# Sixteen heads and k placed from SBUF to SBUF, one bias sum moved on GpSimd, other clock products around the first layer norm

### Which function is being tuned?

```python
h = jnp.concatenate([state_space(x), txt], axis=1)        # (8, 320, 512)
# attention: 32 heads of q, 8 of k and v, 16 wide
xn = layernorm(h)
q, k = rope(xn @ Wq), rope(xn @ Wk)
scores = einsum('bhgqd,bhkd->bhgqk', q, k) / sqrt(16) + causal_mask
h = h + softmax(scores) @ (xn @ Wv) @ Wo
# feed-forward: rms norm, 8-bit rounding by each row's maximum, signs of the weights times their mean size
def bit_linear(x, w, b): return round_by_row(rms_norm(x)) @ (sign(w) * mean(abs(w))).T + b
h = h + bit_linear(gelu(bit_linear(layernorm(h), w1, b1)), w2, b2)
```

### What was edited?

The first layer norm gets other numbers of clock products (3 for 2 ahead of it, 11 for 8 within it, 3 new ones behind the transposes), and those at the start of the attention are gone. The columns of the projection weights are ordered so that a partition of `rope_parts` is pair * 8 + group, and the rope tables likewise. k, the first eight heads and the next eight go by DMA from `rope_parts` straight to their rows of `heads_k` and `heads_q`, in pieces of 64 partitions; ScalarE issues one third of those of k and of the first eight heads. Heads 8 to 15 are placed at the attention's start and waited for at its third group; the last sixteen heads still go through HBM, and are loaded behind the first group's rows of maxima. ScalarE makes 3, 1, 1 weight chunks ahead of the three units' parts instead of 2, 1, 2. GpSimd makes `hb` of tile 0 within tile 1's scales.

```diff
-    cos, sin = (np.tile(f(ang).astype(np.float32).T, (P // PAIRS, 1)) for f in (np.cos, np.sin))
+    cos, sin = (np.tile(np.repeat(f(ang).astype(np.float32).T, KV, axis=0), (2, 1)) for f in (np.cos, np.sin))
...
-    split = lambda w: np.ascontiguousarray(arr(w).reshape(KC, P, -1, PAIRS, 2).transpose(1, 0, 4, 2, 3).reshape(P, KC, 2, -1))
+    split = lambda w: np.ascontiguousarray(arr(w).reshape(KC, P, -1, KV, PAIRS, 2).transpose(1, 0, 5, 2, 4, 3).reshape(P, KC, 2, -1))
...
-        CLOCK, EARLY = 2, 24
+        CLOCK, EARLY = 3, 24
...
+        self.HIGH, self.LOW = ((0, DK), (0, 2 * DK), (0, 2 * DK)), ((2 * DK,), (DK,), (DK,))
+        self.PLACED = 6 * 16
...
-    def store_part(self, engine, u, part):
-
-        rows = self.scratch[u][:, part * DK:(part + 1) * DK, :].rearrange("h (c e) t -> h c (e t)", e=2)
-        engine.dma_start(rows, self.parts[0:self.rows[u], u, part].rearrange("p e t -> p (e t)")).then_inc(self.s_stored[u], 16)
-
-    def load(self, engine, u):
-
-        engine.wait_ge(self.s_stored[u], 32)
-        dst = self.k if u == 0 else self.q[:, (u - 1) * 16:u * 16]
-        rows = self.scratch[u].rearrange("h c t -> c h t")
-        both, high = (dst[DK:3 * DK], dst[0:DK]) if u == 0 else (dst[0:2 * DK], dst[2 * DK:3 * DK])
-        engine.dma_start(both, rows).then_inc(self.s_in[u], 16)
-        engine.dma_start(high, rows[0:DK]).then_inc(self.s_in[u], 16)
+    def place(self, engine, u, part, at, eight=0):
+
+        to, done = (self.k, self.s_in[0]) if u == 0 else (self.q, self.s_in[1] if eight else self.s_first)
+        rows = slice(eight * P // 2, (eight + 1) * P // 2)
+        for e in range(2):
+            row = at + e * PAIRS
+            engine.dma_start(to[row:row + PAIRS, eight * KV:(eight + 1) * KV, :], self.parts[rows, u, part, e, :]).then_inc(done, 16)
+
+    def store_part(self, engine, part):
+
+        rows = self.scratch[part].rearrange("e n c h t -> (n c h) e t")
+        engine.dma_start(rows, self.parts[:, 2, part]).then_inc(self.s_stored, 16)
+
+    def load(self, engine):
+
+        engine.wait_ge(self.s_stored, 32)
+        for n in range(2):
+            dst = self.q[:, (n + 2) * KV:(n + 3) * KV]
+            for at, parts in ((0, (0, 1)), (2 * DK, (0,))):
+                rows = self.scratch[parts[0]:parts[-1] + 1, :, n].rearrange("p e c h t -> (p e) c (h t)")
+                engine.dma_start(dst[at:at + DK * len(parts)].rearrange("r h t -> r (h t)"), rows).then_inc(self.s_in[2], 16)
...
-        CLOCK = 8
+        CLOCK = (11, 3)
...
-                    heads.store_part(sp, u, part)
-                if u == 1:
-                    heads.load(sp, 0)
-                    heads.load(sp, 1)
+                    if u < 2:
+                        heads.place(sp, u, part, (heads.LOW if part else heads.HIGH)[u][0])
+                    else:
+                        heads.store_part(sp, part)
...
+                if u < 2:
+                    act.wait_ge(s_hi, 2 * u + 2)
+                    act.wait_ge(heads.s_fill, 48)
+                    heads.place(act, u, 0, heads.HIGH[u][1])
...
-            for _ in range(CLOCK):
-                nc.tensor.matmul(psV[:, 0].rearrange("p g d -> p (g d)"), ident, consts[:, 0:KV * DK], start=True, stop=True)
+            keep_clock(CLOCK[0])
             for t, (t0, r) in enumerate(TILES):
...
+            keep_clock(CLOCK[1])
             pe.wait_ge(s_zout, KC)
...
-            heads.load(sp, 2)
+            for part in range(2):
+                for at in (heads.LOW if part else heads.HIGH)[1]:
+                    heads.place(sp, 1, part, at, eight=1)
             for g in range(KV):
...
+                if g == 0:
+
+                    heads.load(sp)
...
-            for _ in range(CLOCK):
-                nc.tensor.matmul(psM[0][:, :], consts[:, 0:P], consts[:, 0:512], start=True, stop=True)
-            pe.wait_ge(heads.s_in[0], 32)
-            pe.wait_ge(heads.s_in[1], 32)
+            pe.wait_ge(heads.s_in[0], heads.PLACED)
+            pe.wait_ge(heads.s_first, heads.PLACED)
...
+                if m == KV // 4:
+
+                    pe.wait_ge(heads.s_in[1], heads.PLACED)
                 if m == KV // 2:
 
-                    pe.wait_ge(heads.s_in[2], 32)
+                    pe.wait_ge(heads.s_in[2], 64)
...
-    DURING_PROJECTION, BEFORE_LAYERS = (2, 1, 2), 14
+    DURING_PROJECTION, BEFORE_LAYERS = (3, 1, 1), 14
...
+                if n == 1:
+                    pool.wait_ge(env["s_bias"], 64)
+                    tt(hb[:, 0, :], X[:, 0, :], b2[:, :], ALU.add).then_inc(s_hb, 1)
                 pool.wait_ge(s_az, n + 1)
...
-            pool.wait_ge(env["s_bias"], 64)
-            for n in range(NT - 1):
+            for n in range(1, NT - 1):
                 tt(hb[:, n, :], X[:, n, :], b2[:, :], ALU.add).then_inc(s_hb, 1)
```

More of the change, by code:

```diff
@@ L559, with __init__ @@
     ROWS = 3 * DK
-    def __init__(self, nc, sb, sem, k_rows, q_rows, padding):
+    def __init__(self, nc, sb, sem, scratch, padding):
         self.nc, self.padding = nc, padding
@@ L566, in __init__ @@
         self.s_in = [sem(f"s_heads_in{u}") for u in range(3)]
-        self.s_stored = [sem(f"s_parts_stored{u}") for u in range(3)]
-        self.rows = (KV * PAIRS, P, P)
-        self.scratch = [k_rows, q_rows[0:HEADS // 2], q_rows[HEADS // 2:HEADS]]
+        self.s_first, self.s_stored = sem("s_first_heads_in"), sem("s_parts_stored")
+        self.scratch = scratch
+        self.HIGH, self.LOW = ((0, DK), (0, 2 * DK), (0, 2 * DK)), ((2 * DK,), (DK,), (DK,))
+        self.PLACED = 6 * 16
     def fill(self, engine):
@@ L720, in _, with keep_clock @@
             pe.wait_ge(env["s_attn_w"], 64)
-            for _ in range(CLOCK):
-                nc.tensor.matmul(psV[:, 0].rearrange("p g d -> p (g d)"), ident, consts[:, 0:KV * DK], start=True, stop=True)
+            def keep_clock(times):
+                for _ in range(times):
+                    nc.tensor.matmul(psV[:, 0].rearrange("p g d -> p (g d)"), ident, consts[:, 0:KV * DK], start=True, stop=True)
+            keep_clock(CLOCK[0])
             for t, (t0, r) in enumerate(TILES):
@@ L810, in attention @@
                     tiles.append(("last", g // 2))
-        CLOCK = 3
         EVEN_WEIGHTED, ODD_WEIGHTED, ODD_PART, JOIN, IN_PLACE, INVERT, NORMALISE, PROJECT = 4, 0, 1, (1, 0), (1, 1), ((1, 2), (1, 3)), (1, 4), (0, 1, 2)
@@ L1654, in build @@
         env["loads_early"], env["loads_late"] = loads_early, loads_late
-        heads = Heads(nc, sb, sem, nc.dram_tensor("k_rows", (KV, 2 * DK, SEQ), BF16).ap(), nc.dram_tensor("q_rows", (HEADS, 2 * DK, SEQ), BF16).ap(), padding)
+        heads = Heads(nc, sb, sem, nc.dram_tensor("q_rows", (2, 2, 2, PAIRS, KV, SEQ), BF16).ap(), padding)
         state_space(nc, env, ssm, X, heads)
```

### What does the profiler show before the change?

One profiled execution on the slowest core, in us unless ns is written; L12 is line 12 of the kernel. 1 busy time (PEld: TensorE's weight loads), 2 busy tenths in 40 slices (PEclk: granted clock), 3 DMA queues, 4 the chain that ended last, 5 costly groups with the idle time before them and its releaser, 6 DMA issues. The chain is left out here.

```text
span 176.4 us, 3343 instructions; the slowest of 8 cores (175.3 to 176.4 us)
## 1 busy us (share of the span) xinstructions
PE 126.8 (72%) x1183; PEld 74.7 (42%) x1186; DVE 123.3 (70%) x301; ACT 118.4 (67%) x264; POOL 45.7 (26%) x141
## 2 busy tenths in 40 slices
PE   0000000397659899888899998989999899979891
PEld 0000000397648466744465554434343344424461
DVE  1999999999274475709996499472708867996721
ACT  3999998644351896789155698684964845988330
POOL 1000000000005000001156143262310358987830
PEclk9999999999996988888888888888888888888887
DMA  5899993000006998795034343048910000000002
GB/s 95 240 323 305 249 237 98 0 4 4 4 0 154 278 308 295 184 213 108 1 123 124 119 126 120 0 128 272 234 30 0 0 0 0 2 0 4 25 34 89
DMA packets 7743, 19.97 MB, mean 113 GB/s; under 512 B 880, under 2 KB 3888, under 8 KB 7248
## 3 DMA queue, kind: packets, MB, share of 16 engines
q1 hardware_dynamic: 6576, 15.58, 33.0%
q10 hardware_dynamic: 1152, 4.19, 8.0%
HBM read 18.25 MB, written 1.47 MB: 112 GB/s over the span
## 5 line engine op out<-in xcount | busy, mean ns | idle before, releaser
L535 PE MATMUL psK<-ssm_apart,ssm_v 128*32 128x32 f32 x384 | 11.9, 274 | 35.5 <-ACT ssm_apart L289 35.5
L1041 DVE TENSOR_REDUCE mx<-psP 128x2 f32<-128x512 f32 (+2 forms) x40 | 22.9, 604 | 12.3 <-PE psP L863 7.1
L535 PEld LDWEIGHTS psK<-ssm_apart,ssm_v 128*32 128x32 f32 x384 | 11.6, 192 | 35.7 <-issue 35.7
L1008 ACT ACTIVATE prob<-psS 128x512 f32<-128x512 f32 x32 | 18.7, 605 | 11.7 <-PE psS L890 11.4
L1159 ACT ACTIVATE w_signs<-w_stage 128x1024 bf16<-128x1024 f32 x16 | 16.9, 1054 | 4.6 <-PEq L767 3.2
L1118 POOL TENSOR_SCALAR_AFFINE_SELECT prob<-prob 128x256 f32<-128x256 f32 x32 | 13.0, 409 | 19.7 <-ACT prob L1008 19.1
L1165 ACT ACTIVATE w_stage<-w_stage 128x1024 f32<-128x1024 f32 x16 | 16.9, 1059 | 0.3
L760 PE MATMUL psP<-sb_wo,att 128*128 128x512 f32 (+1 forms) x32 | 14.1, 712 | 0.0
L678 POOL MEMSET ln_power<- 128x3 f32 x1 | 0.1, 101 | 50.9 <-POOLq L150 50.9
L289 ACT ACTIVATE ssm_apart<-ssm_w,consts 128x576 f32<-128x576 f32 (+2 forms) x10 | 7.7, 841 | 7.2 <-DVE ssm_w L495 7.2
L1109 POOL CAST mh<-mx 128x8 bf16<-128x8 f32 x8 | 1.5, 191 | 35.2 <-DVE mx L1041 35.2
(11 more groups left out here) (214 smaller groups left out, 325.2 us busy)
## 6 DMA issues: line engine op xcount, KB each, us to landing
w_stage<-in_w SPq DMA_DIRECT2D x8, 512.0 KB, 10.3
w_stage<-in_w ACTq DMA_DIRECT2D x8, 512.0 KB, 3.6
heads_q<-in_padding SPq DMA_DIRECT2D x1, 1920.0 KB, 21.6
sb_wq<-in_wq SPq DMA_DIRECT2D x1, 1024.0 KB, 9.3
sb_wo<-in_wo SPq DMA_DIRECT2D x1, 1024.0 KB, 14.1
b_rows<-in_b SPq DMA_DIRECT2D x1, 1024.0 KB, 7.0
rope<-in_rope SPq DMA_DIRECT2D x1, 640.0 KB, 7.3
q_rows<-rope_parts SPq DMA_DIRECT2D x4, 160.0 KB, 3.3
```

What stands on the lines that cost most here:

```text
L535: mm = nc.tensor.matmul(psK[bank][j * STEP:(j + 1) * STEP, row - first], V[:, part, :, h], apart[:, part, :, :, h], start=(part == 0), sto ...
L1008: nc.scalar.activation(prob[:, (g // 2) % 2, i % (2 * GQ), :], o[:, :], ACT.Exp, scale=DK ** -0.5).then_inc(s_exp, 1)
L1041: done(nc.vector.tensor_reduce(to, of, AX.X, ALU.max, negate=True), n)
```

### What were the times without the change?

| what | value |
|---|---|
| median of 3 runs | 178.51 us (178.11 to 179.24) |
| the profiled execution | 178.11 us |
| its span on the slowest core | 176.4 us |
| TensorE busy | 126.8 us (72%) |
| VectorE busy | 123.3 us (70%) |
| ScalarE busy | 118.4 us (67%) |
| GpSimd busy | 45.7 us (26%) |
| mean granted clock, core 0 | 0.868 |
| 75 to 79 us: TensorE, VectorE busy | 3.51 us, 0.00 us |

### What was expected?

The prediction took q's way through HBM to bound the kernel where the attention begins. Gains of 3.0 (attention), 0.3 (layer norm) and 0.9 us (feed-forward) summed to 4.2 us: 174.3 us, range 172.6 to 176.4 us.

### What happened to the run time?

Run time went up by 2.0%.

The changed kernel took 182.43 us (median of 4 runs, 180.91 to 183.20) beside 178.47 us for the kernel before (4 runs, 178.11 to 179.24). The ratio is 1.0198, with a 95% interval of 1.0143 to 1.0253. The profiled execution took 180.91 us, with a span of 179.2 us on its slowest core. Three runs of the kernel before in the experiments, at 173.1 to 174.3 us, had all cores at a mean granted clock of 0.95 to 1.00; no run of the changed kernel was like them, so they say nothing about the change.

What follows compares the result with a forecast made beforehand.

Steps and rivals of the forecast that it cites:

- The step that failed: Attention behind the first maxima: order fixed by TensorE and VectorE, so the gain of about 3.0 us reaches the end.
- The start of the attention: Attention's opening: without q's store, wait and load through HBM, block opens at 75.5 us, first maxima about 3.0 us earlier.
- The clock products: Around the layer norm: save about 0.7 us if the clock stays up, cost about 0.3 if not; counted 0.3 gain.
- The moved sum: Feed-forward block: one 1.24 us sum moves into GpSimd's idle time before 145.13 us; about 0.9 us arrive at the end.
- The rival named in the prediction: Attention's start: placements land at 80 us or later, clock falls, maxima 2 us later, about 180 us; slower by >1%: 0.03.

### Why was the prediction wrong?

**The main cause.** The forecast was 174.3 us and the kernel took 182.4 us, because TensorE waited 4.25 us ahead of the attention's fifth group for the last sixteen heads, and then ran at a granted clock of 0.50 until after 98 us. By the times at which VectorE copies each group's row maxima, wait and clock cost 6.20 us together. The loads were slow by their shape: their reads have 4 and 2 as slowest dimension, and their 96 packets of 5,120 bytes went four and then two at a time, from 83.8 to 92.2 us. With the scratch tensor laid out so that 32 or 16 rows are the slowest dimension, the wait was gone on all eight cores, though the loads had no more time; the kernel took 178.3 us, as the stores, now four, held SyncE, and the attention opened 2.1 us later (median over the cores) and at a granted clock of 0.50. With these stores also moved behind the attention's start, all else of the change kept, it took 175.7 us beside 177.9 us for the kernel before.

The Trainium skill states the rule on the page "DMA: Bandwidth & Descriptors", section "Why a DMA increments its semaphore by 16 and not by 1": a DMA is split over the largest number of engines, at most 16, that divides the slowest dimension of both sides. By it these loads get 4, 2, 4 and 2 engines; the packets that start in fours and later in twos agree. So do the updates of the loads' semaphore on all eight cores: beside one at each issue there are 12 = 4 + 4 + 2 + 2 here, 48 = 6 x 8 with the same heads loaded in six pieces of eight rows, and 64 = 4 x 16 with 32 or 16 rows as the slowest dimension.

**The step that failed** is the sentence that behind the first maxima "the order is fixed by TensorE and VectorE, and that gain reaches the end". It took for granted that the last sixteen heads, which still go through HBM, would come in time. Before, they were issued at 77.7 us and used at 91.6 us. The change issues them at 82.3 us and needs them near 88.8 us, so a slack of 14 us became 6.5 us, and at the same time the shape of the load was changed from 768 packets of 640 bytes over in 3.8 us to 96 packets over in 8.5 us. In place of a gain of 3.0 us that reaches the end, the wait and the clock behind it took 6.20 us. Both changes of these loads, the later issue and the new shape, stand in the diff; the prediction looked at neither. The later issue alone would just have left time enough: in the old shape the data had landed 5.7 us behind the first issue (77.69 to 83.36 us), within the slack of 6.5 us. This is an estimate from the trace of the kernel before, as no run has it.

**The start of the attention**, forecast as 3.0 us earlier, was right: the first maxima moved from 79.47 to 76.34 us, 3.13 us. Of this, 0.3 us went again at the third group, where TensorE waited 0.45 us for heads 8 to 15. The three clock products at the attention's start were counted as time saved; what the clock does without them had no term in the sum. On the slowest core that did no harm, but on two of the eight (cores 4 and 5) the clock fell to 0.50 from about 77 to 81 us, and the first copy of maxima came 0.3 us later behind the first maxima.

**The clock products** around the layer norm were forecast to save 0.7 us if the clock stays up, and were counted with 0.3 us. The clock did stay at 1.00. But in the kernel before it had fallen to 0.50 on two of the eight cores only; the rows behind the forecast are of one of these, the slowest. There the first projection's products began at 57.25 us instead of 57.98 us, and TensorE entered the stage 0.33 us earlier, which leaves 0.40 us. On the six other cores the way from the state-space stage to these products took 9.6 us before and after. The term of 0.3 us is mis-sized also because nothing of it reached the attention: the attention opened at 75.42 us beside about 75.47 us, since SyncE's last store issue ended at 75.02 us, and not TensorE, which was done at 73.8 us. With these products and the moved sum alone the kernel took 177.7 us beside 178.4 us, and 0.58 us of that is the sum's.

**The moved sum** (tile 0 plus second bias, now made by GpSimd in an idle time of 1.43 us) was put at 0.9 us and gave 0.57 us. GpSimd was 1.26 us earlier, as forecast (158.05 us, where 155.97 + 3.34 = 159.31 us stood to be expected). The second layer began only 0.56 us earlier (162.29 us instead of 159.51 + 3.34 = 162.85 us). The chain that ended last shows in whose work the rest went, changed kernel, 160 to 162 us:

```profile
160.71 0.71 ACT junk L1521 x2
161.42 0.49 ACT gq L1526
161.91 0.38 issue
162.29 0.96 PE psY L1612 x3
```

ScalarE was still at the squares of the rows when the first turned part was ready.

**The rival named in the prediction**, that the many placements land late, did not occur: TensorE began at 75.62 us with no wait for them. It named the right kind of danger (a transfer that lands late, and a clock that then falls) for the wrong transfer. Added up: -3.13 + 0.27 + 5.30 + 0.90 - 0.57 = +2.77 us, against +2.80 us between the two profiled executions.

**What stays open.** The median of the runs is 4.0 us slower and the profiled execution 2.8 us. In the other runs the slowest core's span was 180.7 to 181.5 us, at a clock of 0.85 to 0.86, while other cores stayed at 177 to 178 us. That points to stretches at 0.50 whose length differs by core and run, but there is no trace of those runs. Within the profiled execution they do differ: from the fourth to the fifth copy of maxima the eight cores take 7.33 to 8.25 us, where the kernel before takes 7.13 or 7.14 us on every core. Open is too why packets took 546 ns, and not 196 ns, when the heads were loaded in pieces of eight rows; that kernel took 180.5 us and TensorE still waited 2.86 us.

### What carries over to other kernels?

When a diff brings work forward, follow every transfer that feeds the later part of it: by how much its issue moves, when its data are needed now, and how long it takes in its new shape. Read the slowest dimension of both sides of each rearranged DMA, since a tensor whose inner halves are picked out can leave 4 or 2 there. Where a short wait falls in front of TensorE, add the slower clock behind it, here 1.88 us for a wait of 4.3 us, and put long DMA issues where no other engine's block ends on them.

### What did the runs show of the hardware that was not expected?

- Issues of DMAs with half the rows are not cheaper for SyncE: four stores of 64 rows held it for 2.58 us (0.65 us each), two of 128 rows for 1.00 us.
- Small DMAs suffer from large ones on few engines: rows of maxima issued at 82.53 us released the scores only at 89.45 us when the loads were issued ahead of them. In the changed kernel the second group's rows, issued at 84.93 and 85.62 us, landed by 93.53 us; the first group's, issued at 80.84 and 81.57 us ahead of the loads, by 83.25 us.
- Twice the engines brought little: in pieces of 8 rows, with eight packets at a time, the 96 packets took 546 ns each and were over in 6.4 us; in loads of 32 and 16 rows, with four and two at a time, they took 196 ns each and were over in 8.6 us; and with 32 and 16 rows as the slowest dimension of both sides they were over in 2.9 us. The Trainium skill, page "SBUF — State Buffer", section "Door 1: The DMA port swizzle", says that the bandwidth depends on how many of the 16 ports the partitions reach, and that four neighbouring partitions share one. By it eight rows reach two ports; the slow packets agree, but no run here separates this from the change in what is read.
- The same idle time of TensorE did not do the same to the clock on every core: behind 1.82 to 1.83 us ahead of the layer norm's products it fell to 0.50 on two cores and stayed at 1.00 on six; with 1.39 us it stayed at 1.00 on all eight. At the attention's start, behind 1.29 to 1.85 us of idle time, it fell to 0.50 on two cores of the changed kernel, and behind 3.1 to 3.8 us, with the stores cut in four, on all eight.
